# The residual of a state-space block added by TensorE, and three products placed in other units and banks

**Profile.** One profiled execution on the slowest core, in us unless ns is written; L12 is line 12 of the kernel. 1 busy time (PEld: TensorE's weight loads), 2 busy tenths in 40 slices (PEclk: granted clock), 3 DMA queues, 4 the chain that ended last, 5 costly groups with the idle time before them and its releaser, 6 DMA issues. The chain is left out here.

```text
span 1629.5 us, 23394 instructions; the slowest of 8 cores (1610.6 to 1629.5 us)
## 1 busy us (share of the span) xinstructions
PE 1306.5 (80%) x8610; PEld 529.2 (32%) x8610; DVE 1354.7 (83%) x1725; ACT 993.1 (61%) x1713; POOL 869.1 (53%) x450
## 2 busy tenths in 40 slices
PE   7665867767767767877867547899999999989997
PEld 4221322322322322322322113423333333327664
DVE  5998998998998998998999999588988988922113
ACT  6566577677667667668668446336767767771110
POOL 3777788888888888888878887230000000000001
PEclk9785887987987986896897768869999999999887
DMA  4122332332342333243332232695211112000000
GB/s 126 41 74 51 75 78 70 78 108 69 77 108 71 79 102 76 73 104 79 73 93 76 83 103 88 176 254 149 49 37 39 29 31 40 1 1 1 0 0 13
DMA packets 58434, 117.11 MB, mean 72 GB/s; under 512 B 6872, under 2 KB 30912, under 8 KB 56880
## 3 DMA queue, kind: packets, MB, share of 16 engines
q1 hardware_dynamic: 57168, 113.23, 27.6%
q0 software_dynamic: 432, 1.57, 0.3%
q10 hardware_dynamic: 720, 0.82, 0.2%
HBM read 94.89 MB, written 20.71 MB: 71 GB/s over the span
## 5 line engine op out<-in xcount | busy, mean ns | idle before, releaser
L573 POOL TENSOR_TENSOR mamba_hc<-mamba_hs,first_c_rows 128x2048 f32<-128x2048 f32 x128 | 588.9, 4601 | 78.9 <-DVE mamba_hs L721 48.3
L721 DVE TENSOR_TENSOR_SCAN mamba_hs<-m_bank,mamba_carry,mamba_dBx 128x512 f32<-128x512 f32 x512 | 621.7, 1265 | 8.0 <-issue 5.7
L1023 ACT ACTIVATE m_bank<-mamba_delta,mamba_small 128x512 f32<-128x512 f32 x512 | 352.8, 690 | 287.4 <-DVE mamba_hs L721 283.5
L1726 ACT ACTIVATE attention_probs<-attention_bank 128x512 f32<-128x512 f32 x512 | 267.9, 602 | 129.1 <-PE attention_bank L1809 129.1
L683 DVE TENSOR_TENSOR mamba_dBx<-m_bank,mamba_dx 128x1536 f32<-128x1536 f32 (+1 forms) x127 | 245.7, 1934 | 29.2 <-PE m_bank L1281 29.2
L1303 PE MATMUL m_bank<-mamba_hc,mamba_ident 32*32 32x512 f32 x4096 | 174.7, 714 | 67.8 <-POOL mamba_hc L573 67.5
L1651 POOL COPY attention_vh<-attention_vtok 128x512 f32<-128x512 f32 x16 | 9.8, 613 | 349.0 <-PE attention_bank L1831 327.8
L1751 DVE TENSOR_REDUCE attention_mx<-attention_bank 128x1 f32<-128x512 f32 x256 | 162.8, 721 | 21.0 <-PE attention_bank L1817 21.0
L1751 DVE TENSOR_REDUCE attention_mx_early<-attention_bank 128x1 f32<-128x512 f32 x256 | 163.3, 685 | 12.9 <-PE attention_bank L1817 9.6
L1817 PE MATMUL attention_bank<-attention_kst,attention_qst 96*128 96x512 bf16 x384 | 150.1, 394 | 3.8 <-DVE attention_mx L1751 3.5
L1809 PE MATMUL attention_bank<-attention_qst,attention_kst 99*128 99x512 bf16 x384 | 143.2, 382 | 3.4 <-ACT attention_probs L1726 3.0
(11 more groups left out here) (241 smaller groups left out, 1796.3 us busy)
## 6 DMA issues: line engine op xcount, KB each, us to landing
first_c_rows<-rows_scratch SPq DMA_DIRECT2D x64, 512.0 KB, 4.7
mamba_b_rows<-rows_scratch SPq DMA_DIRECT2D x80, 256.0 KB, 6.1
k_scratch<-mamba_k_parts SPq DMA_DIRECT2D x48, 128.0 KB, 7.0
attention_kst<-k_scratch SPq DMA_DIRECT2D x12, 384.0 KB, 4.8
src_scratch<-mamba_srcc SPq DMA_DIRECT2D x8, 512.0 KB, 2.6
attention_vtok<-v_scratch SPq DMA_DIRECT2D x1, 4096.0 KB, 21.0
own_w<-in_W SPq DMA_DIRECT2D x2, 2048.0 KB
own_w<-in_W SPq DMA_DIRECT2D x8, 512.0 KB
```

Of the source, the lines that this page charges most:

```text
L573: nc.gpsimd.tensor_tensor(hc[:, u % 2, 0:tiles, :], hs[:, u % 2, 0:tiles, :], c_rows[:, n % C_SLOTS, u % C_GROUP:u % C_GROUP + 1, :].broad ...
L721: nc.vector.tensor_tensor_scan(hs[:, u % 2, ct, :], bank[:, DA_BANKS[n % 2], :], dBx[:, u % 2, ct, :], carry[:, u % NS, ct:ct + 1], ALU.mu ...
L1023: nc.scalar.activation(bank[:, DA_BANKS[n % 2], :], delta[:, c % 2, ct, :], ACT.Exp, scale=a_neg[:, ct, s:s + 1]).then_inc(dA_ready, 1)
L1726: nc.scalar.activation(probs[:, n // 2 % NP, n % 2, :], bank[:, SCORES + n % RING, :], ACT.Exp, scale=float(HD) ** -0.5).then_inc(exp_done, 1)
```

**Timings so far.**

- time, median of 3 runs: 1617.36 us (1615.97 to 1718.86)
- the profiled execution: 1631.18 us
- its span, slowest core (fastest core): 1629.5 us (1610.6 us)
- mean granted TensorE clock, cores 0 to 3 / 4 to 7: 0.873 / 0.860
- VectorE busy over the span: 1354.7 us, 83%
- TensorE matmul busy: 1306.5 us, 80%
- ScalarE busy: 993.1 us, 61%
- GpSimd busy: 869.1 us, 53%

**Task.**

```python
def _L0_attn_ref(x, norm_g, norm_b, in_proj_w, conv_w, conv_b, ...):
    residual = x                       # x is already _layernorm(input)
    xn = (x - mu) * rsqrt(var + eps) * norm_g + norm_b
    x_ssm, z = split(einsum('bld,ed->ble', xn, in_proj_w))
    x_ssm = silu(causal_conv(x_ssm, conv_w) + conv_b)
    dt, B, C = split(einsum('bld,ed->ble', x_ssm, x_proj_w))
    delta = softplus(einsum('blr,dr->bld', dt, dt_proj_w) + dt_proj_b)
    y = _selective_scan(x_ssm, delta, A, B, C, Dp)   # h = exp(delta*A)*h + delta*x*B
    y = y * silu(z)
    out = einsum('ble,de->bld', y, out_proj_w)
    return out + residual
...
x = x + _layernorm(_L0_attn_ref(_layernorm(x), ...))
x = x + _layernorm(_L0_ffn_ref(_layernorm(x), ...))  # attention, then 8 experts
```

**Modification.** The block's result of chunk c - 1 was added to the normalised input by VectorE as it left PSUM (units 3 and 8). Now TensorE adds the normalised input inside the accumulation, by a product with the identity, and ScalarE copies the sum out. The last chunk keeps the addition on VectorE. The gate product g = 1 moves from unit 12 to unit 6 (still in ROW), so the order of the gates is 3, 1, 2, 0. The step product j = 2 goes to SIDE in place of ROW, and the step product j = 3 is issued in unit 12 in place of unit 11; the waits follow.

```diff
@@ -133,9 +133,9 @@
 STATES = NCH * NS
 FIRST_PARTS = tuple((n * SPLITS * HD - n * (n - 1) // 2 * HD, n) for n in range(SPLITS))
 LAST = CT - 1
-GATE_UNITS = 12, 12, 8, 3
+GATE_UNITS = 12, 6, 8, 3
 GATE_BANKS = SIDE, ROW, ROW, ROW
-GATE_ORDER = 3, 2, 0, 1
+GATE_ORDER = 3, 1, 2, 0
 VECTOR_ALONE = 0, 3, 9, 11, 14, 15
 
 
@@ -784,10 +784,6 @@
                     variances()
 
                 scan(n + 3)
-                if s == 3 and back:
-                    block_result(c - 1, 0, SIDE)
-                if s == 8 and back:
-                    block_result(c - 1, 1, SIDE)
                 if s == 13 and front:
                     last_inputs_delta(c + 1)
                 if s == 14 and front:
@@ -969,6 +965,11 @@
                 nc.scalar.preload_act_table_set(SILU_SET)
                 nc.scalar.activation(zs[:, :, :], zs[:, :, :], ACT.Silu).then_inc(zs_ready, 1)
                 nc.scalar.preload_act_table_set(EXP_LN_SET)
+
+            def block_result(c, n, b):
+                act.wait_ge(mo_ps, 2 * c + n + 1)
+                nc.scalar.activation(block_out(c)[:, 2 * n:2 * n + 2, :], bank[:, b, :].rearrange("p (h d) -> p h d", d=D),
+                                     ACT.Copy).then_inc(mo_ready, 1)
 
             def block_normal(c):
                 normalise(MO, c, block_out(c), block_out(c))
@@ -1138,7 +1139,11 @@
                 if s == 10 and front:
                     step_value(c + 1, 0, ROW)
                 if s == 11 and front:
-                    step_value(c + 1, 2, ROW)
+                    step_value(c + 1, 2, SIDE)
+                if s == 3 and back:
+                    block_result(c - 1, 0, SIDE)
+                if s == 8 and back:
+                    block_result(c - 1, 1, SIDE)
                 for g in GATE_ORDER:
                     if s == GATE_UNITS[g]:
                         gate_input(c, g)
@@ -1245,11 +1250,11 @@
                 pe.wait_ge(xp_ready, c + 1)
                 if c and j == 1:
                     pe.wait_ge(parts_ready, c + 1)
-                if c and j == 3:
-                    pe.wait_ge(abs_done, CT * c + 2)
-                    pe.wait_ge(relu_done, CT * c + 2)
+                if c and j >= 2:
+                    pe.wait_ge(abs_done, CT * c + j)
+                    pe.wait_ge(relu_done, CT * c + j)
                 if b == ROW:
-                    pe.wait_ge(dBx_done, NS * (c - 1) + 12 + j // 2)
+                    pe.wait_ge(dBx_done, NS * (c - 1) + 12)
                 nc.tensor.matmul(bank[:, b, :], w_dt[DT_ROW:DT_ROW + R, j * P:(j + 1) * P],
                                  xp[DT_ROW:DT_ROW + R, :], start=True, stop=True).then_inc(dt_ps, 1)
 
@@ -1270,9 +1275,9 @@
                     pe.wait_ge(xmT_ready, KT * (c + 2))
                 if state in (3, 4) and front:
                     pe.wait_ge(xs_ready, CT * (c + 1) + 2 * (state - 2))
-                if state in (12, 13) and front:
-                    pe.wait_ge(abs_done, CT * (c + 1) + 1 + 2 * (state - 12))
-                    pe.wait_ge(relu_done, CT * (c + 1) + 1 + 2 * (state - 12))
+                if state == 12 and front:
+                    pe.wait_ge(abs_done, CT * (c + 1) + 1)
+                    pe.wait_ge(relu_done, CT * (c + 1) + 1)
                 for n, g in enumerate(GATE_ORDER):
                     if GATE_BANKS[g] == ROW and state == GATE_UNITS[g] + 2:
                         pe.wait_ge(z_ready, CT * c + n + 1)
@@ -1336,9 +1341,14 @@
                     pe.wait_ge(mo_ready, 2 * c + 1)
                 if t == TT // 2 and c == NCH - 1:
                     pe.wait_ge(v_ready, 2 * c)
+                residual = c < NCH - 1
                 for g in range(G):
                     last = nc.tensor.matmul(bank[:, b, t % 2 * D:(t % 2 + 1) * D], gate_out[:, g, t * P:(t + 1) * P], w_out[:, g, :],
-                                            start=g == 0, stop=g == G - 1)
+                                            start=g == 0, stop=g == G - 1 and not residual)
+                if residual:
+                    pe.wait_ge(normal[X0], TT * (c + 1))
+                    last = nc.tensor.matmul(bank[:, b, t % 2 * D:(t % 2 + 1) * D], ident[:, :], block_out(c)[:, t, :],
+                                            start=False, stop=True)
                 if t % 2:
                     last.then_inc(mo_ps, 1)
 
@@ -1436,7 +1446,8 @@
                     step_input(c + 1, 0, ROW)
                     step_input(c + 1, 1, SIDE)
                 if s == 11 and front:
-                    step_input(c + 1, 2, ROW)
+                    step_input(c + 1, 2, SIDE)
+                if s == 12 and front:
                     step_input(c + 1, 3, SIDE)
                 for g in GATE_ORDER:
                     if s == GATE_UNITS[g]:
```

**Effect.** The edit saved 0.81% of the run time.

The kernel became 0.8% faster: 1620.88 us before and 1605.59 us after (medians of 20 runs each), a ratio of 0.9919 with a 95% interval of 0.9894 to 0.9943. That is 13 us (9 to 17 us), where 25 us were forecast. The medians take in runs of up to 1722 us in which some of the cores showed a lower clock; the ratio and its interval leave those out. The time itself lies just inside the forecast range of 1579 to 1607 us, but the gain is about half of the forecast one.

What follows compares the result with a forecast made beforehand. The prediction took VectorE to set the pace through the recurrent stage. Gains of 7 + 10 + 10 = 27 us, less 2 us for small new waits, gave 1617.4 - 25 = 1592 us, range 1579 to 1607.

Steps and rivals of the forecast that it cites:

- a gate product in unit 6 finds slack: Gate product moved from unit 12 to unit 6: expected to find slack there, as the one in unit 8 does.
- state 13 no longer waits for a step product in ROW: 7 x 1.43 = 10 us: Before state 13: VectorE's 1.43 us wait per chunk for the shared ROW bank goes, gaining 10 us over seven chunks.
- a further 10 us from state 14: Before state 14: one gate product and its copy go, half of the 2.78 us wait stays, 7 x 1.4 = 10 us gained.
- a scan's decay on ScalarE mostly waits for VectorE, not the other way: Recurrent stage: VectorE sets the pace, busy nearly all the time, and ScalarE's decays mostly wait for it.
- The identity products are TensorE work off the path: Block result's addition, moved to TensorE: the identity products were held to be off the path.
- 9.4 us of additions worth 7 us: Fourteen VectorE additions of 668 ns removed, 9.4 us, less 2 us for statistics waiting some 0.3 us on ScalarE's copy.
- small new waits: Allowance of 2 us taken off the summed gain of 27 us.
- The opposite way: Units 3 and 8 of seven chunks: result copies queued ahead of decays stall scans 3 us each, costing 42 us, giving 1634 us.

**Why the prediction was wrong.**

The time, 1605.6 us, came out inside the forecast range, near its slow end, but the gain was 13 us and not 25, and two steps of the working failed.

**Main cause of the measured gain: one of two gate products left unit 12.** With that move alone the kernel took 0.991 of the time before (0.9886 to 0.9934); the whole change took 0.9919 (0.9894 to 0.9943). Before the change, two gate products stood back to back on TensorE in unit 12, and the row of B that VectorE needs for state 14 had to wait until ScalarE had copied the second product out of the bank that it shares with the row; VectorE idled 1.3 to 2.9 us in each chunk for it, 2.37 us on average. (The forecast took 2.78 us from a single chunk; its own group of rows, 14.7 us over six chunks, gives 2.45 us.) With the gate move alone 0.26 us of this was left, and units 12 and 13 became 2.5 us shorter per chunk. Units 6 and 7, where the product went, grew by only 0.10 to 0.13 us together. The prediction had this mechanism, and that a gate product in unit 6 finds slack, right.

**The step that failed first: "state 13 no longer waits for a step product in ROW: 7 x 1.43 = 10 us", added to a further 10 us from state 14.** The 1.43 us did vanish, but no time came of it. With the two step products moved and nothing else, the kernel took 1.0015 of the time before (1.0004 to 1.0026); with everything except these moves a chunk was 0.55 to 0.67 us shorter than with them. VectorE's next stop, the row of state 14, did not depend on the wait that went. It hangs on a chain of TensorE and ScalarE: step product, its copies, gate product, sum over states, row. The moved fourth step product starts this chain later, since it waits in unit 12 for the third one's copies out of the bank that both now use: the gate product began 5.62 us after the first scan of unit 12, where it began at 5.10 us before the change and with the gate move alone. So the row came at 10.57 us with the whole change and at 10.04 us with the gate move alone (12.28 us before), and units 12 and 13 took 16.73 us against 16.22 us (18.70 us before).

The prediction expected 1.4 us of waiting to be left per chunk out of 4.2 us, all of it before state 14. On average 2.13 us were left out of 3.80 us: 0.90 us before state 14, and 1.23 us of a scan that waits for its decay, a wait that the prediction had at nothing ("a scan's decay on ScalarE mostly waits for VectorE, not the other way"). ScalarE now has to finish the fourth step product's copies, two exponentials and a normalisation ahead of that decay. That wait is not a further loss: VectorE waited for the row of state 14 in each of chunks 1 to 6 even so, and with the exponentials put behind the decay the row came no earlier (10.70 us), 0.87 us of waiting moved to the next scan, and the time stayed at 0.9919. Units 12 and 13 gave 1.96 us per chunk, 13.7 us in all, in place of 20 us.

**The second step that failed: "The identity products are TensorE work off the path", and 9.4 us of additions worth 7 us.** The additions taken from VectorE, 0.67 us twice in a chunk, were worth 0.31 us per chunk, about 2 us in all. In unit 3 nothing was left of them: that unit became 0.58 us shorter and unit 4 0.60 us longer. TensorE had no gap there between two rows, and the identity products put 0.85 us into its chain ahead of the next row that VectorE reads. With the identity products left out, unit 4 was back at 6.41 us (6.98 us with them, 6.38 us before the change); so it was they, and not ScalarE's copy of the result, that held the row back. The first of the two additions stood in the very stretch where its replacement delays VectorE. In unit 8, where VectorE has more work of its own, 0.48 us came back, less 0.15 us in unit 9 for the statistics that wait for ScalarE's copy; the forecast for that wait was 0.3 us. The Trainium skill, in FP8 and Floating Point Precision, under TensorE Precision Notes, counts four passes for a true FP32 product, from which an estimate at 2.4 GHz is 4 x 256 / 2.4 = 0.43 us for each identity product of 256 columns; the trace agrees, with 0.85 us for two. The Trainium skill also says, in Perfetto Trace Analysis under Optimizing Scalar/DVE Operations, that handing work to ScalarE may make sense when VectorE is saturated; here VectorE was, and 1.34 us handed over in a chunk brought 0.31 us.

**The sum again, with what was measured.** Result part 2.2 us in place of 7; units 12 and 13 7 x 1.96 = 13.7 us in place of 20; units 6 and 7 0.9 us more in place of 2 us for small new waits. That is 15 us inside the stage in place of 25, and 13 us by the times. The direction was right and both wrong terms erred to the same side. Inside the 20 us there was some luck: the term for state 14 was put at 10 us, and the gate move alone gives 17 us, which made up for part of the 10 us that the step moves were to give and didn't.

**The opposite way, a longer ScalarE queue that stalls the scans by 3 us in units 3 and 8, did not come.** TensorE worked at its full clock (1.00) through the block product of both units in every chunk but the last, where its mean fell as low as 0.71. ScalarE never stood idle before the copy of the result, and from chunk 1 on no scan of units 3, 4, 8 and 9 waited for a decay on any core. The new ScalarE stall appeared in unit 12, from the other part of the change.

**What to carry to other kernels.**

Waits of one engine that follow each other can't simply be added: find the event that ends the last one (here the row of state 14), and count only what brings that event forward. Before moving an addition from a saturated engine onto an engine "with slack", look at that engine in the same few microseconds, not at its share of the span: 0.85 us on TensorE's back-to-back chain took back all that 0.67 us less on VectorE had given. When a change has several parts, run each alone; here two constants carried the gain and another part cost 0.6 us per chunk.

**What the runs showed of the hardware.**

A gate product of the same size took 1.88 us in unit 3 and 3.75 us in unit 12. The windows of core 0 after the change show why (busy time and count of each engine, then the granted TensorE clock as a share of full speed, DMA share, GB/s):

```profile
463.00:470.00 7.00, 4.20 (x41) 1.79 (x41) 6.94 (x13) 5.13 (x11) 6.83 (x7) 1.00 0.03 8
470.00:476.00 6.00, 1.21 (x33) 0.10 (x1) 5.35 (x5) 4.16 (x9) 5.85 (x4) 0.83 0.00 1
476.00:481.00 5.00, 4.06 (x20) 1.43 (x36) 4.94 (x5) 4.26 (x8) 3.29 (x2) 0.50 0.48 152
481.00:492.00 11.00, 8.70 (x70) 1.47 (x38) 11.00 (x17) 8.87 (x17) 9.56 (x8) 0.50 0.22 80
492.00:497.00 5.00, 3.55 (x5) 1.17 (x4) 3.77 (x4) 4.47 (x8) 5.00 (x3) 0.50 0.26 100
...
543.00:550.00 7.00, 6.61 (x41) 4.80 (x57) 7.00 (x7) 3.73 (x8) 6.39 (x3) 1.00 0.35 68
```

The timeline of TensorE shows what it did as the clock fell:

```profile
476.94 3.75 PE L1258 MATMUL m_bank<-mamba_xp,mamba_w_dt 16*128 16x512 f32 x4 [5.73 <-DVE mamba_dBx L683]
```

It had idled 5.73 us before that, in unit 10, because the first step product, in the shared bank, waits for the state input before it. Before this gap the granted clock was 1.00; from 476 to 497 us, through units 10 to 12, it was 0.50 of full speed, the lower of its two levels, 1.2 GHz. So a product moved from unit 12 into unit 6 also moves out of the stretch where it costs twice as much, which a sum over whole-span means doesn't show. How much of the gain comes from the clock and how much from the freed bank, no run separates. The Trainium skill, in TensorE: Matmul & The Clock Gate, under What's actually happening, describes such a gate that halves the array's clock; the trace agrees with both levels.

ScalarE's copy of the 128x512 result took 0.57 to 0.58 us (its copies of the gate products up to 0.60 us), less than the 0.67 us of VectorE's addition that it replaced. The Trainium skill, in ScalarE: Activation LUTs, under What ACT_TABLE_LOAD costs, gives 186 ns and 0.833 ns for each element, an estimate of 0.61 us for 512; the trace is a little below it, and the measurement decides.
